# A graph LSTM on one core: a third tile of each pass fetched row by row, and two operations moved in the cell update

**Profiler page.** One profiled execution on the slowest core, in us unless ns is written; L12 is line 12 of the kernel. 1 busy time (PEld: TensorE's weight loads), 2 busy tenths in 40 slices (PEclk: granted clock), 3 DMA queues, 4 the chain that ended last, 5 costly groups with the idle time before them and its releaser, 6 DMA issues.

```text
span 1940.3 us, 44276 instructions
## 1 busy us (share of the span) xinstructions
PE 1870.5 (96%) x11166; PEld 1552.3 (80%) x11166; DVE 1351.9 (70%) x2385; ACT 1399.4 (72%) x2566; POOL 1442.3 (74%) x1529
## 2 busy tenths in 40 slices
PE   8899999999999999999999999999999999999999
PEld 4478888888788888888878888788787887888788
DVE  8777777677676766667767677677676676677665
ACT  6876777777677776777767777677676776777775
POOL 6767777777777777777777777777777777777774
PEclk9999999999999999999999999999999999999999
DMA  8767777777777777777777777777777777777775
GB/s 301 234 197 214 209 216 218 218 217 217 218 218 218 217 217 219 217 218 217 217 219 218 217 218 217 219 217 218 217 218 219 217 217 217 218 218 217 217 226 180
DMA packets 145129, 424.18 MB, mean 219 GB/s; under 512 B 35282, under 2 KB 36020, under 8 KB 144844
## 3 DMA queue, kind: packets, MB, share of 16 engines
q0 software_dynamic: 119536, 389.91, 69.0%
q1 hardware_dynamic: 23352, 29.03, 4.5%
q10 hardware_dynamic: 1956, 2.11, 0.4%
HBM read 404.85 MB, written 16.07 MB: 217 GB/s over the span
## 4 chain that ended last, share of the span: by engine, by line
SPq 65%; issue 18%; PE 6%; POOL 4%; DVE 2%; DMA 2%; ACT 2%; ACTq 0%; DVEq 0%; POOLq 0%
SPq L387 49%; SPq L383 15%; POOL rows L497 4%; PE ps L646 2%; DMA gate_table<-rows 1%; PE ps L658 1%; PE ps L659 1%; PE ps L660 1%; DVE cell L1107 1%; PE ps L521 1%; DVE input_part L1092 1%; SPq L424 1%; ACT ps L762 1%; ACT cell L768 1%; DVE h_lo L1126 1%
## 5 line engine op out<-in xcount | busy, mean ns | idle before, releaser
L497 POOL DMA_INDIRECT rows<-gate_table,step_idx x1474 | 1394.7, 946 | 455.6 <-issue 436.0
L646 PE MATMUL ps<-ident,rows 128*128 128x128 f32 x5896 | 787.0, 274 | 34.8 <-DVE h_lo L1126 12.3
L646 PEld LDWEIGHTS ps<-ident,rows 128*128 128x128 f32 x5896 | 687.8, 141 | 154.3 <-issue 26.4
L762 ACT ACTIVATE ps<-ps,bias_cols 128x512 f32<-128x512 f32 (+1 forms) x1235 | 753.4, 639 | 33.0 <-PE ps L660 15.2
L658 PE MATMUL ps<-h_hi,w_hh_hi 128*128 128x512 f32 x1488 | 653.4, 439 | 0.0
L660 PE MATMUL ps<-h_hi,w_hh_lo 128*128 128x512 f32 x1488 | 589.1, 396 | 0.0
L659 PE MATMUL ps<-h_lo,w_hh_hi 128*128 128x512 f32 x1488 | 588.4, 395 | 0.0
L797 ACT ACTIVATE tanh_c<-cell 128x512 f32<-128x512 f32 (+1 forms) x417 | 252.2, 605 | 459.8 <-DVE cell L1107 456.5
L1121 DVE TENSOR_TENSOR ps<-ps,tanh_c 128x512 f32<-128x512 f32 x372 | 260.3, 700 | 277.9 <-ACT tanh_c L797 277.8
L1100 DVE TENSOR_TENSOR ps<-ps,cell 128x512 f32<-128x512 f32 (+1 forms) x403 | 268.6, 666 | 191.2 <-ACT ps L762 191.2
L660 PEld LDWEIGHTS ps<-h_hi,w_hh_lo 128*128 128x128 f32 x1488 | 280.4, 188 | 68.9
(11 more groups left out here) (65 smaller groups left out, 409.8 us busy)
## 6 DMA issues: line engine op xcount, KB each, us to landing
tail_rows<-gate_table SPq DMA_DIRECT2D x3286, 2.0 KB
rows<-gate_table,step_idx POOLq DMA_INDIRECT x1474, 3.9
first_feat<-gate_table SPq DMA_DIRECT2D x896, 2.0 KB
first_feat<-gate_table ACTq DMA_DIRECT2D x896, 2.0 KB
gate_table<-rows SPq DMA_DIRECT2D x49, 256.0 KB
out<-x_sb SPq DMA_DIRECT2D x11, 256.0 KB
x_sb<-x SPq DMA_DIRECT2D x3, 768.0 KB, 8.8
step_idx<-steps SPq DMA_DIRECT2D x32, 24.5 KB, 3.4
```

Source lines behind the costliest of these rows:

```text
L497: pool.indirect_dma_start(rows[:, slot, j, :], None, table, bass.IndirectOffsetOnAxis(ap=step_idx[:, s, g * TPG + j:g * TPG + j + 1].bitca ...
L646: last = nc.tensor.matmul(ps[:, base + q, j * P:j * P + m], src[:, q * hid:(q + 1) * hid], ident[0:m, 0:m], start=(j == 0), stop=first_ste ...
L762: return nc.scalar.activation(bank, bank, ACT.Sigmoid, bias=bias_cols[:, q:q + 1])
```

**Timings so far.**

- time, median of 3: 1941.67 us
- the profiled execution's time: 1942.19 us
- its span: 1940.3 us
- TensorE matmul (PE) busy: 1870.5 us, 96%
- TensorE weight load (PEld) busy: 1552.3 us, 80%
- GpSimd (POOL) busy: 1442.3 us, 74%
- ScalarE (ACT) busy: 1399.4 us, 72%
- VectorE (DVE) busy: 1351.9 us, 70%
- the 16 DMA engines: 219 GB/s, mean
- granted TensorE clock, mean: 0.994 of full

**Computes.**

```python
def step(carry, x_t):
    h, c = carry
    gates = x_t @ w_ih.T + h @ w_hh.T + b
    i, f, g, o = jnp.split(gates, 4, axis=-1)
    c = jax.nn.sigmoid(f) * c + jax.nn.sigmoid(i) * jnp.tanh(g)
    h = jax.nn.sigmoid(o) * jnp.tanh(c)
    return ((h, c), None)
...
deg = edge_index.shape[1] // n
seq = x[col].reshape(n, deg, d)
h_last = _lstm_last(seq, w_ih, w_hh, b_ih + b_hh)
...
h = jnp.maximum(_layernorm(x, axis=-1), 0.0)
x = x + _L0_gnn_ref(h, edge_index, ...)  # h_last @ w_lin.T + b_lin
```

**Modification.**

- A third tile of each pass (unit 25, the same column as that of unit 51) is no longer gathered by GpSimd. ScalarE's queue copies its rows, into a buffer that the normalization used before. The copies for unit 51 are now made in units 0 to 23, those for unit 25 of the next pass in units 26 to 49: of every three units one reads 16 starts into registers and two issue 8 rows each (before: 4 rows in each of 32 units).
- SyncE reads up to 32 starts at once, not 16.
- VectorE makes the low part of h behind the next unit's new cell instead of ahead of its input part.
- ScalarE applies the next unit's input gate ahead of rounding h, always.

```diff
@@ -15,6 +15,7 @@
 EPS = 1e-5
 TAIL_IDX_SLOT = 24
 LOADED = 16
+SYNC_LOADED = 32
 STEPS = 4
 COPIED_COLUMN = 3
 ACT_COLUMN = 47
@@ -101,15 +102,16 @@
     COPIED_UNIT = (STEPS - 1) * sched.width
     assert sched.group(COPIED_UNIT) * TPG + COPIED_TILE == COPIED_COLUMN
 
-    ACT_UNIT = sched.body - 1
-    assert sched.group(ACT_UNIT) * TPG + COPIED_TILE == ACT_COLUMN
+
+    ACT_UNITS = [2 * sched.width - 1, sched.body - 1]
+    assert all(sched.group(k) * TPG + COPIED_TILE == ACT_COLUMN for k in ACT_UNITS)
     assert STEPS * BIG % SLOTS == 0 and STEPS % 2 == 0
 
     table = nc.dram_tensor("gate_table", (n_tiles * P, gates), F32, kind="Internal").ap()
 
 
     ROW = gates * 4
-    n_starts = n_steps + 2 * sched.passes
+    n_starts = n_steps + 3 * sched.passes
     tail_starts = nc.dram_tensor("tail_starts", (n_starts, P), I32, kind="Internal").ap()
 
     with ExitStack() as ctx:
@@ -182,7 +184,7 @@
         tail_idx = sb("tail_idx", [n_starts, P], I32)
         row_starts = sb("row_starts", [1, 2, P], I32)
         copied_starts = sb("copied_starts", [1, P], I32)
-        act_starts = sb("act_starts", [1, P], I32)
+        act_starts = sb("act_starts", [1, 2, P], I32)
 
         cell = sb("cell", [P, GROUPS + 2, W])
         h_hi = sb("h_hi", [P, BIG, W], F32R)
@@ -191,7 +193,8 @@
         first_feat = sb("first_feat", [P, 2, W])
 
         copied_rows = first_feat[:, 0, :]
-        act_rows = first_feat[:, 1, :]
+
+        act_rows = [normed[:, :, :].rearrange("p a d -> p (a d)"), first_feat[:, 1, :]]
         tanh_c = sb("tanh_c", [P, 2, W])
         h_tail = sb("h_tail", [P, tail])
         ps = ctx.enter_context(nc.psum_tensor("ps", [P, 8, 512], F32))
@@ -309,7 +312,7 @@
 
         def is_copied(i, k):
 
-            return k in (COPIED_UNIT, ACT_UNIT) and not (isinstance(i, int) and i == 0)
+            return k in (COPIED_UNIT, *ACT_UNITS) and not (isinstance(i, int) and i == 0)
 
         def tail_copies(i, s):
@@ -394,9 +397,9 @@
 
                     sp.wait_ge(rows_used, sched.full(i - 1, COPIED_UNIT) + 1)
                     sp.sem_inc(tails_cleared, 1)
-                for r0 in range(COPIED_ROWS * s, COPIED_ROWS * (s + 1), LOADED):
+                for r0 in range(COPIED_ROWS * s, COPIED_ROWS * (s + 1), SYNC_LOADED):
                     copy_some(lambda a, b: copied_starts[:, a:b], lambda r: copied_rows[r:r + 1, :],
-                              r0, r0 + LOADED, copied_landed)
+                              r0, r0 + SYNC_LOADED, copied_landed)
 
             def copy_tail(i, s):
@@ -408,9 +411,9 @@
 
                 wait_from_one(sp, tail_used, t - 1)
                 sp.sem_inc(tails_cleared, 1)
-                for r0 in range(0, tail, LOADED):
+                for r0 in range(0, tail, SYNC_LOADED):
                     copy_some(lambda a, b: row_starts[:, buf, a:b], lambda r: tail_rows[r:r + 1, buf, :],
-                              r0, min(r0 + LOADED, tail), tail_landed[buf])
+                              r0, min(r0 + SYNC_LOADED, tail), tail_landed[buf])
 
             def load_steps(i):
                 for s in range(STEPS):
@@ -636,7 +639,7 @@
                     slot = slot_of(k)
 
                     def copied_tile(k):
-                        return copied_rows if k == COPIED_UNIT else act_rows
+                        return copied_rows if k == COPIED_UNIT else act_rows[ACT_UNITS.index(k)]
 
                     def rows_in(q):
                         tiles = ([(tail_rows[0:tail, s % 2, :], tail)] if is_tail
@@ -669,14 +672,15 @@
 
                         tiles_a_pass = TPG * (STEPS * BIG // SLOTS)
                         tiles = TPG * ((sched.full(0, k) - BIG) // SLOTS + 1)
-                        for unit_of in (COPIED_UNIT, ACT_UNIT):
+                        for unit_of in (COPIED_UNIT, *ACT_UNITS):
                             if slot == slot_of(unit_of) and not (isinstance(i, int) and i == 0):
 
                                 tiles_a_pass -= 1
                                 tiles += k < unit_of
                         pe.wait_ge(rows_landed[slot], 16 * tiles_a_pass * i + 16 * tiles)
                         if is_copied(i, k):
-                            pe.wait_ge(copied_landed if k == COPIED_UNIT else act_landed, 16 * P * i)
+                            pe.wait_ge(copied_landed if k == COPIED_UNIT else act_landed[ACT_UNITS.index(k)],
+                                       16 * P * i)
 
                     wait_from_one(pe, cand_active, unit - 1)
                     last = rows_in(CAND)
@@ -803,41 +807,49 @@
 
 
 
+            HALF = 2 * sched.width
             copy_work = {}
-            for s in range(STEPS):
-                for n, first in enumerate((0, TAIL_AT)):
-                    r0, k0 = COPIED_ROWS * s + LOADED * n, sched.width * s + first
-                    copy_work[k0] = ("read", r0, r0 + LOADED)
-                    for m in range(LOADED // TPG):
-                        copy_work[k0 + 1 + m] = ("issue", r0 + TPG * m, r0 + TPG * (m + 1))
+            for n, k0 in enumerate((HALF, 0)):
+                for r0 in range(0, P, LOADED):
+                    k = k0 + 3 * (r0 // LOADED)
+                    copy_work[k] = ("read", n, r0, r0 + LOADED)
+                    copy_work[k + 1] = ("issue", n, r0, r0 + LOADED // 2)
+                    copy_work[k + 2] = ("issue", n, r0 + LOADED // 2, r0 + LOADED)
+
+            places_loaded = {HALF - 1: 0, sched.body - 1: 1}
+            assert not copy_work.keys() & places_loaded.keys()
             starts_read = {}
 
-            def load_act_starts(i):
-                act.dma_start(act_starts[:, :], tail_starts[bass.ds(n_steps + sched.passes + i, 1), :]
-                              ).then_inc(act_starts_loaded, 16)
+            def load_act_starts(n, i):
+                act.dma_start(act_starts[:, n, :], tail_starts[bass.ds(n_steps + (n + 1) * sched.passes + i, 1), :]
+                              ).then_inc(act_starts_loaded[n], 16)
 
             def copy_rows(i, k):
-                last = isinstance(i, int) and i == sched.passes - 1
-                if k == ACT_UNIT - 1 and not last:
-                    if isinstance(i, int) and i == 0:
+                first, last = (isinstance(i, int) and i == end for end in (0, sched.passes - 1))
+                if k in places_loaded and not last:
+                    n = places_loaded[k]
+                    if first and n == 0:
                         act.wait_ge(tail_starts_stored, 16)
-                    load_act_starts(i + 1)
-                if k not in copy_work or isinstance(i, int) and i == 0:
+                    load_act_starts(n, i + 1)
+                if k not in copy_work:
                     return
-                what, r0, r1 = copy_work[k]
+                what, n, r0, r1 = copy_work[k]
+
+                if n == 0 and last or n == 1 and first:
+                    return
                 if what == "issue":
                     for r in range(r0, r1):
-                        act.dma_start(act_rows[r:r + 1, :].bitcast(U8), table_bytes[:, bass.ds(starts_read[r], ROW)]
-                                      ).then_inc(act_landed, 16)
+                        act.dma_start(act_rows[n][r:r + 1, :].bitcast(U8), table_bytes[:, bass.ds(starts_read.pop(r), ROW)]
+                                      ).then_inc(act_landed[n], 16)
                     return
                 if r0 == 0:
-                    act.wait_ge(act_starts_loaded, 16 * i)
+                    act.wait_ge(act_starts_loaded[n], 16 * (i + 1 - n))
                     act.sem_inc(copies_cleared, 1)
 
-                    act.wait_ge(rows_used, sched.full(i - 1, ACT_UNIT) + 1)
+                    act.wait_ge(rows_used, sched.full(i - n, ACT_UNITS[n]) + 1)
                     act.sem_inc(copies_cleared, 1)
                 _, starts = nc.values_load_multi_w_load_instructions(
-                    act_starts[:, r0:r1], engines=[mybir.EngineType.Activation],
+                    act_starts[:, n, r0:r1], engines=[mybir.EngineType.Activation],
                     min_val=0, max_val=(n_nodes - 1) * ROW,
                     skip_runtime_bounds_check_because="the DMA itself checks the address of the row")
                 starts_read.update(zip(range(r0, r1), starts))
@@ -854,20 +866,16 @@
                     if following:
                         activate_cand(*following)
                         activate_forget(*following)
-
-                    early = following and sched.first_step(*following)
                     raw = first_units.index(k) if raw_unit(i, k) else None
                     if raw in LATE_UNITS:
                         r = LATE_UNITS[raw]
                         for f in range(TPG * r, TPG * (r + 1)):
                             if f in ACT_TILES:
                                 norm_first_act(f)
-                    if early:
+                    if following:
                         activate_input(*following)
                     if is_split(i, k):
```

(13 more changed lines are left out.)

**Outcome.** Change in run time: +2.9%.

With the change the kernel takes 1999.12 us, the median of 4 runs (1995.56 to 1999.75), beside 1942.05 us (1941.22 to 1943.14) for the kernel before in the same comparison. The ratio is 1.029, with a 95% interval of 1.0277 to 1.0302: slower by about 57 us. The profiled execution has a span of 1997.9 us, against 1940.3.

The account below looks back on a forecast made before the run. The prediction took GpSimd's gathers to bound the kernel: 1941.7 us, less 8.8 for seven fewer gathers and 2 for a faster loop, gives 1931 us, range 1923 to 1943.

Parts of the forecast that it names:

- that eight copies fit: ScalarE's queue: eight row copies 0.32 us apart take 2.6 us and end near 1473.7, 0.5 us before the tanh.
- The rival named: ScalarE's queue: copies 0.9 us later behind the output gate push the tanh; 22 us, about 1964 us; chance of slower 0.14.
- two units of 0.4: ScalarE, copies starting late: the tanh is pushed by 0.4 us in two of every three units.
- the 0.6 reckoned: ScalarE, copies starting late: the third unit gives back 0.6 us, leaving a net 0.2 us, 16 times a pass.
- The late low part: TensorE's output bank two units on: the low part of h comes later, most behind the loop branch; no size given.
- The gathers hold the kernel before: GpSimd: 1,474 gathers of 1.255 us, 1,850 us in all, never standing still between 400 and 1800 us.
- The estimate that the loop would fall under TensorE's time: ScalarE and VectorE, tanh to tanh: 4.57 us falls to about 4.0, so TensorE sets the full units.
- the forecast gain: GpSimd: one gather fewer in each of 7 passes saves 8.8 us, with about 2 us more from the faster loop.
- some 2 more: Faster loop of ScalarE and VectorE: 1 to 3 us from less slot waiting early and less lag at the end.

**Why the prediction was wrong.**

**The outcome and its cause.** The forecast was 1931 us, faster; the change measured 1999.12 us against 1942.05, slower by 2.9%. The cause is where the eight row copies stand on ScalarE's queue: between the output gate, which waits for TensorE's last sums of a unit, and the tanh of the cell, in a kernel whose new order has taken away TensorE's lead and put the low part of h at the end of the way back to TensorE's bank. With four of the eight moved behind the next unit's forget gate, and nothing else changed, the kernel took 1932.59 us (0.9949 of the kernel before, 0.9932 to 0.9966); with half of the copies left out, 1935.12 us.

**The step that failed: that eight copies fit.** The prediction took from the trace of the kernel before that the copies begin 1.5 us after a tanh, last 2.6 us and end 0.5 us before the next tanh. Their length was right: 2.7 us measured. Their start was not: it was read in a kernel whose ScalarE is slower than TensorE, where the sums for the output gate are long done. The same prediction said that the new order would make TensorE the slower of the two, and then the output gate, with all that is queued behind it, comes when TensorE is done: 3.0 us after the tanh, in the changed kernel and also in the one with the new order alone. 3.0 + 2.7 = 5.7, and the measured step from tanh to tanh was 5.85 us against TensorE's 4.55. The tails were left out of this step altogether: even with the order of the kernel before, eight copies ahead of a tail's tanh ended after its cell was there, and that tanh came 4.27 us after the one before it instead of 3.36.

**The rival named, and its price.** The prediction did name late copies behind an output gate that waits for TensorE, with a time of about 1964 us, and gave a slower kernel a chance of 0.14. It let the copies come 0.9 us late; they came 1.5 us late (3.0 against 1.5). So the first unit of a cycle lost 1.30 us (5.85 against 4.55), where two units of 0.4 were reckoned. The third gave 0.58 back, near the 0.6 reckoned, and the second 0.25, which leaves 0.47 us a cycle (14.12 against 3 x 4.55 = 13.65), not 0.2. That it can't be given back in full is the matter of a ring: the transposes of the output bank wait for the low part of h of two units before, the low part now comes behind the next cell, and so two units take 9.45 us where TensorE needs 9.10, and TensorE does not make up lost time. The late low part got one sentence in the prediction and no time. With eight copies in a row, it alone cost 106 us: three tiles in the old order took 1954.73 us, and 2061.22 with only the low part moved.

**Where the time went.** Between the changed kernel and that with half of the copies lie 65 us of span (1997.9 and 1933.0). Summed over both traces, 41 of them lie in the steps from tanh to tanh into and out of the 32 tails (279.9 against 238.6 us) and 24 in all the other steps. So most of the loss is at the tails, where the units are shorter; the cycle of full units, which the prediction reckoned with, is the smaller share. At the tails themselves TensorE's wait for the low part explains 11 of the 41 us (57.4 against 46.3 us); how the rest divides between the copies ahead of a tail's tanh and the unit behind the tail is left open.

**The two parts need each other for the loss.** The new order alone measured 0.9992 of before (0.9982 to 1.0001), the third tile alone 1.0044 (1.0027 to 1.0061), both 1.029. In the old order TensorE's output sums are ready when ScalarE comes to them, so eight copies begin 1.6 us behind a tanh and, between full units, end before the cell is there, and the low part is made earlier; in the new order with four copies they end in time. The place of the input gate, ahead of rounding h, is not at fault: with the rounding put back ahead of it and all else kept, the kernel took 2061.22 us, since the way from tanh to low part grew from 4.47 to 4.94 us.

**What was right.** The gathers hold the kernel before. With the new order alone, in which the input gate waits 0.5 us for TensorE in nearly every unit, the time stayed, and GpSimd was never held longer than 0.3 us from 400 to 1800 us. The last gather ended at 1918.3 us before and the kernel 22.0 us behind it; with the whole change but half of its row copies, and so seven gathers fewer, it ended at 1910.3 us and the kernel 22.7 us behind it. But a GpSimd that never stands still is not enough to say so: with three tiles in the old order it did not stand still either, and the kernel ended 42.2 us behind its last gather, since the cell update had fallen back at the tails. The estimate that the loop would fall under TensorE's time was right as well: where no copies are issued, the changed kernel goes from tanh to tanh in 3.97 us, catching up. And the forecast gain, 7 x 1.255 = 8.8 us of gathers and some 2 more, is the size of what the kernel with the copies cut in two gained: 1943.32 - 1932.59 = 10.7 us. That the 2 us come from the faster loop is not shown: the change also lets SyncE read more starts at once, TensorE waited 7.3 us for single rows in first_feat from 400 to 1800 us in the kernel before and not at all in the changed one, and no run changed this alone. The Trainium skill says ("Trainium Kernel Development and Optimization", Key Constraints) that issuing DMAs from several engines concurrently "only saves the sequencer's issue time". The runs agree, as GpSimd's 8.8 us are most of the gain of 10.7, and they show the other side, that ScalarE's queue pays: 128 copies x 0.32 = 41 us a pass for the one gather of 1.255 us that GpSimd saves.

**What to carry to other kernels.**

Work that is put into an engine's idle time must be placed by the waits it will stand behind in the new kernel, not by where the idle time lay in the old trace: an engine made faster meets its supplier, and all that is queued behind its last wait moves with it. Check the shortest unit too, not only the common one: here the tails took 41 of 65 us. Before a step is moved later because it is off the loop, follow who waits for its result, here a bank two units on, and add up that ring against the bounding engine's time. Split filler work over all the holes of a period, so that no single one has to hold it.

**What the runs showed of the hardware.**

- A row copy of 2 KB whose address is read from a register takes 0.32 us of ScalarE's queue. Eight took 2.7 us in the changed kernel (1435.72 to 1438.43) and 3.0 with the rounding put back (1412.96 to 1415.99), and in that time no activation behind them started, though one ahead did: the output gate ran at 1436.03 while copies were issued from 1435.72 on.
- With three tiles and the low part of h still made ahead of the new cell, the loop runs through the rounding of h. Putting the input gate (0.57 us from its start to that of the rounding) in front of the rounding made each step between full units 5.06 us instead of 4.57, and the kernel 2129.98 us instead of 1954.73, more than any other move of this study.
